# Relations of a four-layer graph network in fp32 matmuls over all 128 rows, and a last node stage with a ring of rows and a store by chunks

## The chip, the cores and the metric

The kernel runs on one core of a Trainium2 chip. Its time is the device time of one execution in microseconds (us). TensorE is called PE here, its weight loads PEld, VectorE DVE, ScalarE ACT, GpSimd POOL, and SyncE, which only issues DMAs, SP.

## The reference, cut to what matters

There are 12500 nodes with 64 features and 200000 edges sorted by their target node, each edge with a relation (9 of them) and 32 attributes. Four layers follow one another, each of the form x = x + f(relu(layernorm(x))).

```python
# layer 0, only its last weights reach the output (h: the normed nodes)
T = jnp.einsum('ne,reo->rno', h, weights[2])            # 18 matrices of 64 x 64
m0 = T[rel, src] + biases[2][rel]                        # added up at src
m1 = T[rel + 9, dst] + biases[2][rel + 9]                # added up at dst
x = x + segment_sum([m0, m1], [src, dst]) / count
# layer 1: mean, max, min and std of h[src] over each dst, three scalings, a matmul, a batch norm
# layer 2: x + segment_sum(h[dst], src)
# layer 3
m = relu(h[src] + edge_attr @ We.T + be)
a = h + segment_sum(m, dst)
x = x + relu(a @ W1.T + b1) @ W2.T + b2
```

In layer 0 a message depends only on the node at which it is added up and on the relation. So its sum is, for each node, the 18 products T of that node, each plus its bias, weighted by the share of the node's edges that have this relation.

## The kernel before, in words

Nodes lie in 98 tiles of 128 (node = 128 a + p for tile a and partition p), in the SBUF arrays X (the running x) and H (the normed h). Fourteen chunks of seven tiles are the unit of the node stages. Edges lie in 128 lanes of 1568. The program is a row of blocks with a barrier between two.

**First blocks (L266 to L1002).** A setup block fills constants on POOL (L295 clears or fills ones_b, then ident, shift and others, each step waited for) and splits indices on DVE (L344 to L376, the last a bf16 copy of ident). A long block follows: DVE sorts the edges by source, POOL gathers blocks of sorted edges by indirect DMA (L643, 98 gathers in 14 chunks behind a ring of two), and DVE counts, chunk by chunk, how many edges of each relation every node has (L780, L783, L789). Between the chunks' counts DVE and ACT do the first layer norm and cut the weights of layer 0 in parts. SP loads x and then the weights into Z (L618 to L624). At c == 11 to 13 ACT and DVE make from them, in bf16, the first, second and third part of each weight (w_00, w_11, w_20) and of the bias (b_parts); the subtractions on DVE are L877, L878, L882 and L884, and the settling of the counts (L810 to L821) stands behind the last of them. One more block corrects the counts by a shift between partitions, done with fp32 matmuls of the matrices shift and wrap (L1012, L1014; four of each written), and makes the weights C of the 18 products for every node.

**Relations (L1096 to L1300).** For tile m:
- POOL splits H of the tile into three bf16 parts h0, h1, h2 in four steps (L1149, L1152, L1155, L1157), each waiting for the one before by a semaphore, and the first for the transposes of tile m - 2.
- PE transposes the parts by two bf16 matmuls with ident_b (L1169) into a PSUM bank; ACT copies 128x256 of it to hT (L1193).
- PE computes 18 x 64 = 1152 products in three banks of 384 columns, each from four bf16 matmuls: the bias parts against ones, and three products of parts (L1183).
- ACT scales nine of the 18 blocks of 64 columns by C (L1203), DVE the other nine (L1236), DVE adds them up for a pair of tiles in four halving steps of 1152, 512, 256 and 128 elements (L1251) and a last one (L1257), and adds the result to X (L1263).
PSUM banks and products have two buffers each. PE writes the transposes of tile m + 1 ahead of the products of tile m. In ACT's queue the copy of tile m + 1 stands before the scalings of tile m. In DVE's queue the halving steps of one pair alternate with the multiplications of the next.

**Edge stages.** Three stages (max and sums of layer 1, sums of layer 2, messages of layer 3) gather a row per edge with POOL's indirect DMAs (L1445, L1895, L2059), add along the lanes and write running sums to DRAM tables r1, r2, r3.

**Node stages.** After each edge stage a node stage fetches, for each node, the row at its last edge. The PNA node stage of layer 1 (L1618) and the one of layer 2 (L1980) are written out chunk by chunk with a ring of four chunks of rows. That of layer 3, gine_nodes, has two chunk buffers and hardware loops: DVE copies seven indices to a window (L1038), POOL gathers by them (L1032), DVE masks the rows and adds H (L2193, L2198), PE transposes (L2234), multiplies by W1 (L2241) and by W2 with the bias as a 65th row (L2247), ACT evacuates between (L2261, L2266), and DVE adds to X (L2205). In DVE's queue the inputs of chunk c + 1 stand before the outputs of chunk c. When this block is done, a last block stores X to out by one DMA (L2284).

The terms of the relations' products before:

```python
terms = ((ones_b[:, :], b_parts), (hT[:, k, 0, :], w_00), (hT[:, k, 0, :], w_11),
         (hT[:, k, 1, :], w_20))
for q, (left, right) in enumerate(terms):
    mm = pe.matmul(bank[3 * k + c][:, 0:384], left, right[:, cols], start=q == 0, stop=q == 3)
```

Of the kernel before, what the change touches and what calls it, by code (L numbers as in the profile page):

```python
# [22 lines left out]
FP32 = mybir.dt.float32  # L23
BF16 = mybir.dt.bfloat16
# [6 lines left out]
P = 128  # L31
# [8 lines left out]
RING = 7  # L40
# [122 lines left out]
def build(nc, x3, srcL, dstL, dstprev, typeL, attrT, w0, w1, b1r, gam, bet,  # L163
          weT, g1T, g1b, g2T, out):
    ctx = ExitStack()
    with ctx:
# [41 lines left out]
        ident_b = sb("ident_b", [P, P], BF16)  # L208
# [19 lines left out]
        def lane_ends(dve, step, seen, gate, same, first_end, chain, work, length):  # L228
# [11 lines left out]
        W, rest_w, B, rest_b = (Z[:, k * 2 * REL * F:(k + 1) * 2 * REL * F] for k in range(4))  # L240
        b_1 = Z[:, 8 * REL * F:9 * REL * F].bitcast(BF16)
        cut_a, cut_v, w_in = sem("cut_a"), sem("cut_v"), sem("rel_w")
# [10 lines left out]
        w_00, w_11, w_20, b_parts = (weights.enter_context(nc.sbuf_tensor(n, [P, 2 * REL * F], BF16))  # L253
                                     for n in ("w_00", "w_11", "w_20", "b_parts"))
        ones_b = weights.enter_context(nc.sbuf_tensor("ones_b", [P, P], BF16))
        with ExitStack() as st:
# [15 lines left out]
            with nc.Block() as block:  # L272
# [8 lines left out]
                def _(pool):  # L281
# [13 lines left out]
                    step(pool.memset(ones_b[:, :], 1.0))  # L295
# [28 lines left out]
                def _(dve):  # L324
# [51 lines left out]
                    step(dve.tensor_copy(ident_b[:, :], ident[:, :]))  # L376
# [222 lines left out]
            with nc.Block() as block:  # L599
                @block.sync  # L600
                def _(sp):
# [45 lines left out]
                def _(dve):  # L647
# [202 lines left out]
                    for c in range(NCH):  # L850
# [15 lines left out]
                        elif c in (8, 9):  # L866
                            spread(dve, normed, c - 8)
                            if c == 9:
                                dve.memset(B, 0.0).then_inc(cut_v, 1)
# [20 lines left out]
                def _(act):  # L890
# [20 lines left out]
                    for c in range(NCH):  # L911
# [8 lines left out]
                        elif c == 11:  # L920
                            act.wait_ge(w_in, 5 * 16)
                            act.activation(w_00[:, :], W, ACT.Copy).then_inc(cut_a, 1)
                            act.activation(b_parts[:, :], B, ACT.Copy).then_inc(cut_a, 1)
                        elif c == 12:
                            act.wait_ge(cut_v, 3)
                            act.activation(w_11[:, :], rest_w, ACT.Copy).then_inc(cut_a, 1)
                            act.activation(b_1, rest_b, ACT.Copy).then_inc(cut_a, 1)
                            act.wait_ge(cut_a, 4)
# [1402 lines left out]
```

## Time and profile before

| | us |
|---|---|
| median of 3 runs | 7409.28 |
| lowest, highest | 7404.77, 7410.34 |
| the profiled execution | 7388.76 |
| its span in the profile | 7387.0 |
| relations, first POOL split to last DVE addition | 740.4 to 1003.3 |
| last node stage, from its first index copy | 7238.5 |

The profile is of one execution. Busy time is the time in which an engine has an instruction at work; the durations of PE and DVE instructions overlap a little with those behind them, so a pace is read from the starts. "Idle before" names what ended a wait. The granted clock (PEclk) is 1.00 at 2.4 GHz and 0.50 at 1.2 GHz. Source lines are those of the kernel before.

### The profile page before, as it was taken

To read this page: it belongs to the slowest core of one execution; us is meant where nothing else is said; L and a number is where in the kernel's file an instruction comes from. 1 tells how busy PE (TensorE), PEld (TensorE's weight loads), DVE (VectorE), ACT (ScalarE), POOL (GpSimd) and SP (SyncE) were. 2 spreads that over 40 slices of the span, in tenths; PEclk is the share of its full clock that TensorE was granted. 3 is DMA by queue.
4 is the path that set the end of the run, shared out by engine and by line. 5 is a ranking of instruction groups with operands and counts; after the bars stand their busy time and mean duration, and the time that the engine had idled before them with its cause. 6 is when DMAs were issued, how large, how long until landed. Compare 5 with 4: busy or idle time off the path is not lost. (4 is left out here: it accounts for less than half of the span.)

```text
span 7387.0 us, 116673 instructions
## 1 busy us (share of the span) xinstructions
PE 2633.8 (36%) x10228; PEld 2012.7 (27%) x10228; DVE 3004.5 (41%) x8400; ACT 572.5 (8%) x2290; POOL 5092.7 (69%) x5491
## 2 busy tenths in 40 slices
PE   0000844444444444610000000000176666666667
PEld 0000424333333333510000000000155555554554
DVE  9986865444444444542222222222332332333322
ACT  0001841000000000230000000000000000000001
POOL 5206657777777777637777777777777777777776
PEclk6555975555555555755555555555555555555555
DMA  1002014444444444312222222222222222222221
GB/s 45 11 19 65 0 45 142 133 128 133 130 130 130 134 128 135 125 45 56 55 55 54 55 55 54 56 54 51 48 71 69 69 68 68 69 68 68 69 68 45
DMA packets 398229, 554.90 MB, mean 75 GB/s; under 512 B 146901, under 2 KB 249299, under 8 KB 396214
## 3 DMA queue, kind: packets, MB, share of 16 engines
q1 hardware_dynamic: 214264, 362.95, 13.6%
q0 software_dynamic: 163968, 180.43, 13.1%
q14 instruction: 871, 7.14, 0.3%
q10 hardware_dynamic: 19104, 4.02, 0.3%
q8 instruction: 22, 0.36, 0.0%
HBM read 217.16 MB, written 326.61 MB: 74 GB/s over the span
## 5 line engine op out<-in xcount | busy, mean ns | idle before, releaser
L1895 POOL DMA_INDIRECT G<-htab,row_src x1526 | 1452.4, 952 | 554.3 <-issue 463.2
L1445 POOL DMA_INDIRECT G<-htab,row_dst x1526 | 1456.6, 955 | 534.2 <-issue 456.6
L2059 POOL DMA_INDIRECT G<-htab,row_dst x1526 | 1451.7, 951 | 465.3 <-issue 464.7
L1932 DVE SCALAR_TENSOR_TENSOR Wo<-Wo,gate_src,G 128x64 f32<-128x64 f32 x1526 | 435.5, 285 | 1468.2 <-DMA G<-htab,row_src 1292.7
L1514 DVE SCALAR_TENSOR_TENSOR Wo<-Wo,gate_dst,bank 128x128 f32<-128x128 f32 x1568 | 537.9, 343 | 1107.9 <-DMA r<-Wo 874.5
L1465 PE MATMUL bank<-G,minus 128*128 128x128 f32 (+1 forms) x1568 | 549.6, 454 | 1102.5 <-DVE Wo L1518 819.5
L2075 PE MATMUL bank<-We,attr 33*128 33x64 f32 x3136 | 770.9, 424 | 0.0
L2075 PEld LDWEIGHTS bank<-We,attr 33*128 33x128 f32 x3136 | 697.5, 325 | 208.9 <-issue 208.9
L1465 PEld LDWEIGHTS bank<-G,minus 128*128 128x128 f32 x1568 | 410.7, 322 | 1206.9 <-issue 885.8
L1309 PE MATMUL bank<-ident,Wo 128*128 128x128 f32 (+1 forms) x4 | 1.4, 414 | 1937.8 <-PEq L1887 1923.9
L2079 PE MATMUL bank<-G,ident 128*128 128x256 f32 (+1 forms) x784 | 469.6, 702 | 533.3 <-DMA G<-htab,row_dst 533.2
L2113 DVE TENSOR_SCALAR D<-bank 128x256 f32<-128x256 f32 x392 | 166.5, 425 | 1185.4 <-PE bank L2079 1077.9
L1518 DVE SCALAR_TENSOR_TENSOR Wo<-Wo,gate_max,bank 128x128 f32<-128x128 f32 x1568 | 535.7, 342 | 6.9 <-issue 5.4
L1309 PEld LDWEIGHTS bank<-ident,Wo 128*128 128x128 f32 (+1 forms) x4 | 0.5, 167 | 1938.4 <-issue 1938.4
L2123 DVE SCALAR_TENSOR_TENSOR Wo<-Wo,gate_dst,D 128x64 f32<-128x64 f32 x1568 | 444.2, 283 | 157.9 <-DVE Wo L2123 10.7
L1466 PE MATMUL bank<-G,ident 128*128 128x128 f32 (+1 forms) x1568 | 497.4, 421 | 0.0
L1466 PEld LDWEIGHTS bank<-G,ident 128*128 128x128 f32 x1568 | 428.6, 333 | 0.0
L2079 PEld LDWEIGHTS bank<-G,ident 128*128 128x128 f32 x784 | 196.3, 311 | 604.2 <-DMA G<-htab,row_dst 599.8
L643 POOL DMA_INDIRECT HY<-src_blocks,src_blk_i x98 | 116.1, 1185 | 351.8 <-DMA src_blocks<-HY 322.2
L1484 ACT ACTIVATE bank<-bank 128x128 f32<-128x128 f32 x784 | 169.3, 260 | 1789.2 <-PE bank L1466 1055.6
L1322 ACT ACTIVATE lasts<-bank 64x128 f32<-64x128 f32 (+1 forms) x3 | 0.9, 309 | 3859.4 <-PE bank L1311 3859.4
L1203 ACT ACTIVATE prod<-bank,C 128x64 f32<-128x64 f32 x882 | 194.3, 329 | 40.2 <-PE bank L1183 40.1
(344 smaller groups left out, 3398.9 us busy)
## 6 DMA issues: line engine op xcount, KB each, us to landing
r<-Wo SPq DMA_DIRECT2D x392, 512.0 KB
GR<-htab ACTq DMA_DIRECT2D x9408, 0.2 KB
GR<-htab SPq DMA_DIRECT2D x6720, 0.2 KB
r<-Wo SPq DMA_DIRECT2D x784, 128.0 KB
G<-htab,row_dst POOLq DMA_INDIRECT x3052
attr<-attrT SPq DMA_DIRECT2D x392, 64.0 KB
G<-htab,row_src POOLq DMA_INDIRECT x1526
X<-x SPq DMA_DIRECT2D x1, 3136.0 KB, 11.2
```

The source lines that it names most:

```text
L1203: act.activation(prod[:, b, k, r, :], bank[3 * k + c][:, o:o + F], ACT.Copy, scale=C[:, bass.ds(m, 1), r:r + 1].rearrange("p a r -> p (a r ...
L1445: pool.indirect_dma_start(G[:, r, k, :], None, htab[0], bass.IndirectOffsetOnAxis(by_dst["row"][:, t:t + 1], 0)).then_inc(gathered[r], 16)
L1465: pe.matmul(to[:, 0:w], minus[:, :], x, start=True, stop=True)
L1466: mm = pe.matmul(to[:, 2 * F:2 * F + w], ident[:, :], x, start=True, stop=True)
L1514: dve.scalar_tensor_tensor(two(Wo[:, b, k, 0:2 * F]), two(before_it[:, 0:2 * F]), by_dst["gate"][:, t], of_k[:, 1:3], ALU.mult, ALU.add).t ...
L1518: dve.scalar_tensor_tensor(two(Wo[:, b, k, 2 * F:4 * F]), two(before_it[:, 2 * F:4 * F]), gate_max[:, t], of_k[:, 0:2], ALU.add, ALU.max). ...
L1895: pool.indirect_dma_start(G[:, r, k, :], None, htab[1], bass.IndirectOffsetOnAxis(by_src["row"][:, t:t + 1], 0)).then_inc(gathered[r], 16)
L1932: dve.scalar_tensor_tensor(Wo[:, b, k, :], before_it, by_src["gate"][:, bass.ds(n * GRP + k, 1)], row, ALU.mult, ALU.add).then_inc(sum_don ...
L2059: pool.indirect_dma_start(G[:, r, k, :], None, htab[2], bass.IndirectOffsetOnAxis(by_dst["row"][:, t:t + 1], 0)).then_inc(gathered[r], 16)
L2075: pe.matmul(bank[b][:, k * F:k * F + F], attr[:, b, k * P:k * P + P], We[:, :], start=False, stop=False)
L2079: mm = pe.matmul(bank[b][:, 0:k * F], ident[:, :], G[:, r, 0:k, :].rearrange("p k f -> p (k f)"), start=False, stop=j is None)
L2123: dve.scalar_tensor_tensor(Wo[:, b, k, :], before_it, by_dst["gate"][:, bass.ds(n * GRP + k, 1)], D[:, q, k, :], ALU.mult, ALU.add).then_i ...
```

## The change

- ident_b, ones_b and the bf16 parts of weights, bias and H are gone, with POOL's split and with ACT's and DVE's steps that made the parts. Instead w_rel holds the fp32 weights on partitions 0 to 63, the bias on partition 64, and zeros from POOL's memset below. SP loads it by one DMA behind that of X.
- hT has 128 partitions in fp32: H transposed on 0 to 63, ones on 64, zeros below, the last two set by DVE once at the start of the relations.
- PE transposes H by one fp32 matmul with ident (64 columns of weights) and makes each bank of 384 products by one fp32 matmul over all 128 rows. Its loop over tiles is written out. ACT copies 64x128 of the transpose.
- gine_nodes is written out chunk by chunk. POOL gathers by end_i directly into a ring of four chunks, waiting for DVE's first step on the chunk four before; the windows are gone. SP stores each chunk of X when its additions are done, and the block of the last store is gone.

```diff
-        w_00, w_11, w_20, b_parts = (weights.enter_context(nc.sbuf_tensor(n, [P, 2 * REL * F], BF16))
-                                     for n in ("w_00", "w_11", "w_20", "b_parts"))
-        ones_b = weights.enter_context(nc.sbuf_tensor("ones_b", [P, P], BF16))
+        w_rel = weights.enter_context(nc.sbuf_tensor("w_rel", [P, 2 * REL * F], FP32))
...
-                    step(pool.memset(ones_b[:, :], 1.0))
+                    step(pool.memset(w_rel[F:P, :], 0.0))
...
-                    step(dve.tensor_copy(ident_b[:, :], ident[:, :]))
...
-                    sp.wait_ge(keys_in, 32)
-                    sp.wait_ge(cut_v, 1)
-                    for h in range(2):
-                        sp.dma_start(W[h * F:h * F + F, :], w0[0:F, :]).then_inc(w_in, 16)
-                    for row in (0, 32, 64):
-                        sp.dma_start(B[row:row + 1, :], w0[F:F + 1, :]).then_inc(w_in, 16)
+                    sp.wait_ge(hz, 1)
+                    sp.dma_start(w_rel[0:F + 1, :], w0).then_inc(w_in, 16)
...
-                            dve.wait_ge(cut_a, 2)
-                            dve.tensor_tensor(rest_w, W, w_00[:, :], ALU.subtract).then_inc(cut_v, 1)
-                            dve.tensor_tensor(rest_b, B, b_parts[:, :], ALU.subtract).then_inc(cut_v, 1)
-                        elif c == 13:
-                            dve.wait_ge(cut_a, 6)
-                            dve.wait_ge(cut_v, 3)
-                            dve.tensor_tensor(w_20[0:F, :], rest_w[0:F, :], w_11[0:F, :], ALU.subtract
-                                              ).then_inc(cut_v, 1)
-                            dve.tensor_tensor(b_parts[64:65, :], rest_b[64:65, :], b_1[64:65, :], ALU.subtract
-                                              ).then_inc(cut_v, 1)
...
-                        tiles(pool, split)
...
                         def transpose(m, k):
-                            pe.wait_ge(hs_ready, m * 4 + 4)
                             wait(pe, hT_ready, m - 1)
-                            pe.sem_inc(pe_passed, 1)
-                            for q in range(2):
-                                mm = pe.matmul(bank[6 + k][:, q * P:q * P + P],
-                                               hp[:, k, q:q + 2, :].rearrange("p q f -> p (q f)"), ident_b[:, :],
-                                               start=True, stop=True)
-                            mm.then_inc(hT_psum, 1)
+                            pe.matmul(bank[6 + k][0:F, 0:P], H[:, m, :],
+                                      ident[:, :], start=True, stop=True).then_inc(hT_psum, 1)
...
                             for c in range(3):
+                                pe.matmul(bank[3 * k + c][:, 0:384], hT[:, k, :], w_rel[:, 384 * c:384 * c + 384],
+                                          start=True, stop=True).then_inc(m_ready, 1)
+                        pe.wait_ge(w_in, 16)
+                        pe.wait_ge(unit_row, 2)
+                        transpose(0, 0)
+                        for m in range(NT):
+                            if m + 1 < NT:
+                                transpose(m + 1, (m + 1) % 2)
+                            products(m, m % 2)
...
-                            act.activation(hT[:, k, :, :].rearrange("p q n -> p (q n)"), bank[6 + k][:, 0:2 * P],
-                                           ACT.Copy).then_inc(hT_ready, 1)
+                            act.activation(hT[0:F, k, :], bank[6 + k][0:F, 0:P], ACT.Copy).then_inc(hT_ready, 1)
...
+                        dve.memset(hT[F:P, :, :], 0.0).then_inc(unit_row, 1)
+                        dve.wait_ge(unit_row, 1)
+                        dve.memset(hT[F:F + 1, :, :], 1.0).then_inc(unit_row, 1)
...
+                        for c in range(NCH):
+                            nodes = slice(c * CH, c * CH + CH)
+                            sp.wait_ge(x_done, c * 2 + 2)
+                            sp.dma_start(out[:, nodes, :], X[:, nodes, :]).then_inc(stored, 16)
+                        sp.wait_ge(stored, NCH * 16)
...
-                        fetch(pool, r3, win, R, win_ready, fetched)
+                        for c in range(NCH):
+                            wait(pool, u, (c - RING) * 2 + 1)
+                            for k in range(CH):
+                                m = c * CH + k
+                                pool.indirect_dma_start(R[:, c % RING, k, :], None, r3,
+                                                        bass.IndirectOffsetOnAxis(end_i[:, m:m + 1], 0)
+                                                        ).then_inc(fetched[c % RING], 16)
...
-        stored = sem("stored")
-        with nc.Block() as block:
-            @block.sync
-            def _(sp):
-                sp.dma_start(out, X[:, :, :]).then_inc(stored, 16)
-                sp.wait_ge(stored, 16)
```

## Rows read from the trace of the kernel before

**Rows 1.** The page: busy time of each engine, and its costliest group of the last edge stage.

```profile
PE 2633.8 (36%) x10228; PEld 2012.7 (27%) x10228; DVE 3004.5 (41%) x8400; ACT 572.5 (8%) x2290; POOL 5092.7 (69%) x5491
...
L2059 POOL DMA_INDIRECT G<-htab,row_dst x1526 | 1451.7, 951 | 465.3 <-issue 464.7
```

**Rows 2.** Windows, 745 to 1003 us: us, engines in the page's order, PEclk, DMA share, GB/s.

```profile
770.00:990.00 220.00, 190.64 (x1184) 105.33 (x1182) 197.72 (x424) 184.98 (x842) 146.36 (x339) 1.00 0.00 0
```

**Rows 3.** Timeline of DVE, relations: start us, us, engine line op out<-in xcount [idle <-releaser].

```profile
765.91 1.45 DVE L1251 TENSOR_TENSOR prod<-prod 128x1152 f32<-128x1152 f32 x1 [0.25 <-ACT prod L1203]
...
770.35 1.46 DVE L1251 TENSOR_TENSOR prod<-prod 128x1152 f32<-128x1152 f32 x1
...
776.33 1.46 DVE L1251 TENSOR_TENSOR prod<-prod 128x1152 f32<-128x1152 f32 x1 [0.24 <-ACT prod L1203]
```

**Rows 4.** Timeline of POOL and PE in the relations.

```profile
906.38 1.14 POOL L1155 CAST hp<-rest 128x64 bf16<-128x64 f32 x1 [0.17 <-POOL rest L1152]
...
908.06 0.27 PE L1169 MATMUL bank<-ident_b,hp 128*128 128x128 bf16 x2 [0.68 <-POOL hp L1157]
```

**Rows 5.** Groups of instructions of the whole span, by line.

```profile
L1980 POOL DMA_INDIRECT R<-r,out_end_i x98 | 97.9, 999 | 32.0 <-issue 29.6 <-PEq L1973 2.5
...
L1032 POOL DMA_INDIRECT R<-r,win x98 | 96.3, 982 | 32.4 <-issue 26.2 <-DVE win L1038 6.2
...
L1169 PE MATMUL bank<-ident_b,hp 128*128 128x128 bf16 x196 | 27.0, 219 | 47.3 <-POOL hp L1157 47.3
...
L2053 POOL MEMSET attr<- 1x2048 f32 x1 | 1.8, 1796 | 9.3 <-POOLq L1973 9.3
```

**Rows 6.** Timeline of DVE at the start.

```profile
9.29 1.79 DVE L344 TENSOR_TENSOR gate_dst<-HY 128x1567 bf16<-128x1567 int32 x1 [9.29 <-DMA dstprev_i<-dstprev]
...
31.38 0.22 DVE L376 CAST ident_b<-ident 128x128 bf16<-128x128 f32 x1
```

**Rows 7.** Timeline of POOL and DVE at the end of the first block.

```profile
704.94 2.11 POOL L643 DMA_INDIRECT HY<-src_blocks,src_blk_i  x1 [0.30 <-issue]
...
710.37 0.39 DVE L780 TENSOR_TENSOR prod<-HY,thr 128x224 f32<-128x224 f32 x1 [2.87 <-DMA HY<-src_blocks,src_blk_i]
...
712.23 1.34 DVE L882 TENSOR_TENSOR w<-Z,w 64x1152 bf16<-64x1152 f32 x1
...
714.98 0.26 DVE L810 CAST got_i<-src_got 128x196 int32<-128x196 f32 x1
```

**Rows 8.** Timeline of POOL and PE at the start of the relations.

```profile
740.40 0.24 POOL L1149 CAST hp<-HY 128x64 bf16<-128x64 f32 x1 [32.08 <-SPq L1139]
...
742.06 0.37 PE L1169 MATMUL bank<-ident_b,hp 128*128 128x128 bf16 x2 [14.05 <-POOL hp L1157]
```

**Rows 9.** Timeline in the PNA node stage: fp32 matmuls and weight loads.

```profile
3105.84 0.35 PEld L1778 LDWEIGHTS bank<-HY,ones 128*128 128x128 f32 x2
...
3106.00 0.92 PE L1778 MATMUL bank<-HY,ones 128*128 128x448 f32 x2
...
3106.75 0.27 PE L1759 MATMUL bank<-ident,R 128*128 128x128 f32 x1
```

**Rows 10.** Timeline of DVE at the end of the relations.

```profile
995.40 1.36 DVE L1251 TENSOR_TENSOR prod<-prod 128x1152 f32<-128x1152 f32 x1 [0.43 <-ACT prod L1203]
...
999.67 2.87 DVE L1251 TENSOR_TENSOR prod<-prod 128x1152 f32<-128x1152 f32 x4
```

**Rows 11.** DMA issues: engine op xcount, KB each, median us to landing.

```profile
htab<-HY SPq DMA_DIRECT2D x14, 224.0 KB, 2.0
out<-X SPq DMA_DIRECT2D x1, 3136.0 KB, 8.8
```

**Rows 12.** Windows: L1012 and L1014, the PNA node stage, the last node stage.

```profile
724.00:726.00 2.00, 2.00 (x7) 0.95 (x6) 1.09 (x2) 0.00 (x0) 0.00 (x0) 1.00 0.00 0
...
3100.00:3165.00 65.00, 55.84 (x322) 46.33 (x321) 43.67 (x164) 28.77 (x69) 35.89 (x35) 1.00 0.26 74
...
7300.00:7365.00 65.00, 58.12 (x180) 34.53 (x178) 13.71 (x35) 17.02 (x30) 49.77 (x51) 0.50 0.14 26
```

More of the change, by code:

```diff
@@ L1022, in _ @@
                     act.activation(col["t0"][:, :], col["deg"][:, :], ACT.Ln, bias=1.0).then_inc(nd_act, 1)
-        def fetch(pool, table, win, R, win_ready, fetched):
-            def one(j, q):
-                pool.wait_ge(win_ready, j * 2 + q + 1)
-                pool.sem_inc(pool_passed, 1)
-                for k in range(CH):
-                    pool.indirect_dma_start(R[:, q, k, :], None, table,
-                                            bass.IndirectOffsetOnAxis(win[:, q, k:k + 1], 0)).then_inc(fetched[q], 16)
-            chunks(pool, one)
-        def window(eng, win, index, j, q, win_ready):
-            eng.tensor_copy(win[:, q, :], index[:, bass.ds((j * 2 + q) * CH, CH)]).then_inc(win_ready, 1)
         def norm(i, table):
@@ L1110, in tmp @@
                     return st.enter_context(nc.sbuf_tensor(unique(name), shape, dt))
-                rest = tmp("rest", [P, F])
-                hp = tmp("hp", [P, 2, 3, F], BF16)
-                hT = tmp("hT", [P, 2, 2, P], BF16)
+                hT = tmp("hT", [P, 2, P])
                 prod = tmp("prod", [P, 2, 2, 2 * REL, F])
                 res = tmp("res", [P, 2, 2, F])
-                def tiles(eng, one):
-                    for k in range(2):
-                        one(k, k)
-                    with eng.Fori(1, NT // 2) as i:
-                        for k in range(2):
-                            one(i * 2 + k, k)
@@ L1125, in ahead @@
-                def ahead(eng, front, back):
-                    front(0, 0)
-                    for k in range(2):
-                        front(k + 1, 1 - k)
-                        back(k, k)
-                    with eng.Fori(1, NT // 2 - 1) as i:
-                        for k in range(2):
-                            front(i * 2 + k + 1, 1 - k)
-                            back(i * 2 + k, k)
-                    front(NT - 1, 1)
-                    back(NT - 2, 0)
-                    back(NT - 1, 1)
@@ L1178, in products @@
                             for c in range(3):
-                                cols = slice(384 * c, 384 * c + 384)
-                                terms = ((ones_b[:, :], b_parts), (hT[:, k, 0, :], w_00), (hT[:, k, 0, :], w_11),
-                                         (hT[:, k, 1, :], w_20))
-                                for q, (left, right) in enumerate(terms):
-                                    mm = pe.matmul(bank[3 * k + c][:, 0:384], left, right[:, cols],
-                                                   start=q == 0, stop=q == 3)
-                                mm.then_inc(m_ready, 1)
-                        ahead(pe, transpose, products)
+                                pe.matmul(bank[3 * k + c][:, 0:384], hT[:, k, :], w_rel[:, 384 * c:384 * c + 384],
[7 more added lines that the diff above has]
+                            products(m, m % 2)
                     @block.scalar
@@ L2207, in outputs @@
                                                   ALU.add).then_inc(x_done, 1)
-                        for q in range(2):
-                            window(dve, win, end_i, 0, q, win_ready)
                         dve.memset(hid[F:F + 1, :, :], 1.0).then_inc(unit_row, 1)
-                        inputs(0, 0)
-                        inputs(0, 1)
-                        outputs(0, 0)
-                        with dve.Fori(1, NCH // 2) as j:
-                            inputs(j, 0)
-                            outputs(j - 1, 1)
-                            inputs(j, 1)
-                            outputs(j, 0)
-                        outputs(NCH // 2 - 1, 1)
+                        inputs(0)
+                        for c in range(1, NCH):
+                            inputs(c)
+                            outputs(c - 1)
+                        outputs(NCH - 1)
                     @block.tensor
```

61 lines of the change are left out of this document (13 added, 48 removed).

## The prediction

> **What bounds the kernel now.** I read the page first [rows 1]: POOL is busy for 69% of the span, and nearly all of that is the row gathers of the three edge stages (the last has 1526 of them at 0.95 us). The change touches none of these, so most of the 7387 us stays. What it can move lies in four places: the end of the first block (to 720 us), the relations (740 to 1003 us), the last node stage (from 7238 us) and the final store.
>
> In the relations I read the windows, then the timeline, then the groups. Over 220 us DVE is busy for 198, PE for 191, ACT for 185 and POOL for 146, with PE's granted clock at 1.00, the 2.4 GHz level [rows 2]. No engine is full, so the question is which one holds the others. The work goes by pairs of tiles, and DVE's 128x1152 addition opens each pair. It starts at 765.91, 770.35 and 776.33 [rows 3]: one pair takes 4.44 us, the next 5.98, and so on in turn, 5.21 on average. Before the long one's end DVE waited for ACT and PE. Behind these stands POOL: a cast takes 1.14 us, and then PE's transposes sit idle for 0.68 us until POOL's last step [rows 4]. In all PE waits 47.3 us for that step [rows 5]. POOL's four operations a tile, with a semaphore after each, are a chain about as long as the tile.
>
> **The change, part by part.**
>
> (a) *Start.* DVE's cast of ident_b goes, 0.22 us on DVE's path [rows 6]. POOL clears 64x1152 of w_rel instead of ones_b; by the 1.8 us for 2048 elements [rows 5] that is about 1.0 us. DVE waits for the input loads until 9.29 us [rows 6], and POOL's start-up of some twenty short steps is over before; without that cover it would cost up to 1.0. Gain 0.2.
>
> (b) *End of the first block.* After the last count DVE does L882 and L884 before its settling steps: 712.23 to 714.98, 2.75 us on the path [rows 7]. They go. L877 and L878 lie before DVE's wait of 2.87 us for the last gathers, so on DVE they were free. But a gather beside them took 2.11 us on POOL [rows 7] where a mean one takes 0.98 [rows 5], and the gathers are what DVE then waits for: 1.1 us. The Trainium skill ("SBUF — State Buffer", section "Who interferes with whom") infers that a tensor_tensor leaves descriptor writing alone; by it this 1.1 would be 0. The row has the long gather right beside two of them, so I keep it. ACT's six casts go too; nothing waits for the copies behind them until after these DVE steps. SP's five loads become one of about 290 KB, issued behind the load of X; nothing is queued behind it on SP and nobody reads it before 740 us. Gain 3.9; bounds 2.7 and 5.
>
> (c) *Start of the relations.* POOL's first split begins at 740.40 and lets the first transpose go at 742.06 [rows 8]. Now the transpose reads H directly, after two memsets of 256 elements on DVE, by L2053's pace at most 0.2 us each [rows 5]. PE's new waits, for the weights and for these memsets, hold only PE's first transpose, for which ACT and DVE would wait. Gain 1.4; bounds 0 and 1.7.
>
> (d) *The relations' pace.* PE had twelve bf16 matmuls and two transposes a tile. Now it has three fp32 matmuls of 384 columns, each of two instructions, and a transpose of two of 128. At the 1.00 clock two fp32 instructions of 448 columns take 0.75 us from the first to what follows [rows 9], 0.84 ns a column: 6 x 0.32 + 2 x 0.11 = 2.15 us a tile, 4.3 a pair. ACT was busy for 185 us over the 42 pairs of the window, 4.4 a pair [rows 2], and its copy of hT shrinks to a quarter of the outputs. DVE keeps its ten operations; with POOL silent, in the last pairs, the same sequence takes from 995.40 to 999.67, 4.27 us [rows 10], beside the 4.44 of the short pair. POOL does nothing. So what is late next is DVE itself, with PE and ACT close behind. Both ends: 4.3 (all three at their own pace) and 5.21 (no gain). I take 4.45, near the pair that the trace shows when POOL holds nobody. 48 steps from pair to pair x (5.21 - 4.45) = 36.5 us; bounds 0 and 44.
>
> A fp32 weight load takes 0.19 us (0.35 for two), and there are 8 a tile. Both loads of L1778 lie inside the 0.75 us of its two matmuls [rows 9], so I cost them at nothing; bare they are 8 x 0.19 = 1.5 us a tile. The Trainium skill ("TensorE: Matmul & The Clock Gate", section "Weight-path perf modes — Fast Weight Load (FWL) and DoubleRow") says that fp32 gets no fast weight load. That speaks against this change; as a result of its own it is the third rival.
>
> (e) *Last node stage.* The ring of four looks like more run-ahead, but POOL is the pace here already: its 98 gathers are busy for 96.3 us with 32.4 idle between, of which only 6.2 are put down to the index copies; the stage at L1980 has this same ring and needs 97.9 + 32.0 [rows 5]. Of its idle 2.5 us are the stage's start, so at most 3.7 can go; I take 2. The chunk stores run beside the gathers, as they do there, and that stage is 1.2 us longer. SP's new waits hold only its own later stores. Gain 2; bounds -1 and 4.
>
> (f) *End.* The store of all of X lands 8.8 us after its issue, a chunk store of 224 KB in 2.0 [rows 11]. The thirteen stores before the last are gone by then, since the chunks come 9 us apart. Gain 6.8; bounds 4 (were the last store to take as long again as such a one, and more) and 7.5 (with the barrier ahead of it).
>
> Sum: 0.2 + 3.9 + 1.4 + 36.5 + 2 + 6.8 = 50.8, **51 us**. The profiled execution took 7388.76 us (span 7387.0), so it would come to 7338. The median of the three runs is 7409.28, 20.5 above it; I carry the 51 over as they are: **7358 us**.
>
> **The rivals.**
>
> *PE, ACT and DVE hold one another up (0.28).* All need 4.3 to 4.45 us a pair, with two buffers and a semaphore between each. The copy of hT stands in ACT's queue behind nine scalings, and PE's products wait for it. For it: so little slack. Against it: the short pair of 4.44 has the same handshakes. At 4.8 a pair the relations give 20 instead of 36.5: 7409 - 34 = 7375 us.
>
> *The clock stays low in the relations (0.05); the slower side.* The place is the three products a tile. At 0.50, the 1.2 GHz level, each instruction takes twice as long, a pair 8.6 us: 48 x (8.6 - 5.2) = 163 us lost where I count 36.5 gained: 7409 - 14 + 163 = 7558 us. It decides once about 12 of the 49 pairs run low (12 x 4.15 = 50, all that I gain). For it: the last node stage is busy on PE for 58 of 65 us at 0.50, while the PNA node stage, busy for 56 of 65, has 1.00 [rows 12]; busy share does not separate them, and half of the new rows hold zeros. Against it: the new forms are 128*128 as in the second of these, and at 724 to 726 us L1012 and L1014, fp32 with shift matrices that are nearly all zeros, run at 1.00 [rows 12].
>
> *Weight loads come to light (0.02).* A tile takes 2.15 + 1.5 = 3.65 us, a pair 7.3: 48 x 2.1 = 101 lost, 7409 - 14 + 101 = 7496 us. Against it is L1778's row.
>
> *POOL's split was not what held the pairs (0.05).* They stay near 5.21: only 14 us, 7395 us. Against it stand PE's 47.3 us of waits.
>
> The forecast itself has 0.60.
>
> **How the numbers follow.** A measurement of this kernel can tell some 0.2% (15 us) from no change. Faster by more: 0.60 + 0.28 + half of the last rival, 0.91. Within it: the other half, 0.02. Slower: 0.05 + 0.02 = 0.07. The range: the best pace adds 7 and the other upper bounds 3 to the 51, which gives 7348; 8 more for a shift of level between executions (the profiled one stands 20 off the others, which spread over 5.6), 7340. Upwards it takes in the first rival with 5 of margin, 7380.
>
> **What would show it.** In the changed profile: pairs 4.3 to 4.6 us apart and the relations over near 961 us; the clock at 1.00 there and 0.32 us between PE's instructions; DVE's settling straight behind its last count; the last store landing 2 us after its issue. I am wrong if the clock in the relations is below 1.00, if the pairs stay above 5, or if the gathers of an edge stage change their pace.

## The result and the profile after

| | before | after |
|---|---|---|
| median, us | 7407.02 (4 runs, 7401.93 to 7410.34) | 7350.88 (4 runs, 7344.56 to 7356.85) |
| the profiled execution, us | 7388.76 | 7356.85 |
| its span, us | 7387.0 | 7355.1 |

The ratio is 0.9923, 95% interval 0.9910 to 0.9935: 56 us faster. The profiled execution of before lies 13 us under the lowest of its four other runs; a second profile of the same relations code (in the second experiment) points to why, so differences are given against both.

The forecast of 7358 lies 7 us from the result, inside the range, but the sum behind it does not hold in its parts. First the windows of the kernel after (us; busy time of PE, PEld, DVE, ACT and POOL with their instructions; PEclk; DMA share; GB/s), the first to be read against [rows 2], the last, which holds the last node stage and the end, against [rows 12]:

```profile
770.00:990.00 220.00, 214.30 (x687) 107.36 (x686) 196.28 (x443) 181.84 (x868) 0.00 (x0) 0.99 0.00 0
770.00:940.00 170.00, 170.00 (x546) 85.11 (x546) 151.66 (x342) 142.93 (x683) 0.00 (x0) 1.00 0.00 0
...
7300.00:7365.00 65.00, 46.72 (x143) 28.10 (x143) 10.01 (x22) 13.18 (x23) 31.39 (x32) 0.56 0.13 38
```

POOL does nothing in the relations, as foreseen, but PE went from 191 to 214 of 220 us, and in the stretch that ends well before the relations do (at 989.4) it is busy for 170.00 of 170. It is the pace now. The timeline of DVE, beside [rows 3]:

```profile
766.80 1.36 DVE L1152 TENSOR_TENSOR prod<-prod 128x1152 f32<-128x1152 f32 x1 [0.38 <-ACT prod L1104]
...
771.79 1.36 DVE L1152 TENSOR_TENSOR prod<-prod 128x1152 f32<-128x1152 f32 x1 [0.37 <-ACT prod L1104]
...
776.78 1.36 DVE L1152 TENSOR_TENSOR prod<-prod 128x1152 f32<-128x1152 f32 x1 [0.38 <-ACT prod L1104]
```

The pairs come 4.99 us apart, every one alike, where 4.45 was forecast. What PE does in that time, in the timelines of its matmuls and of its weight loads, here one tile:

```profile
767.73 0.43 PE L1071 MATMUL bank<-ident,HY 128*64 128x128 f32 x2
768.09 2.20 PE L1079 MATMUL bank<-w_rel,hT 128*128 128x384 f32 x6
770.22 0.43 PE L1071 MATMUL bank<-ident,HY 128*64 128x128 f32 x2
```

```profile
767.73 0.19 PEld L1071 LDWEIGHTS bank<-ident,HY 128*64 128x64 f32 x2 [0.55 <-issue]
768.09 1.59 PEld L1079 LDWEIGHTS bank<-w_rel,hT 128*128 128x128 f32 x6 [0.17 <-issue]
770.22 0.19 PEld L1071 LDWEIGHTS bank<-ident,HY 128*64 128x64 f32 x2 [0.55 <-issue]
```

A tile is 2.49 us of PE without a gap (767.73 to 770.22): 0.36 for the two instructions of the transpose (expected 0.22) and 2.13 for the six of the products (expected 1.93). The rows of the loads stand beside it: L1071's first load starts with its own matmul and not ahead of it, and so does the first load of L1079 behind.

At the end of the first block, POOL's gathers and DVE, beside [rows 7]:

```profile
700.73 3.59 POOL L633 DMA_INDIRECT HY<-src_blocks,src_blk_i  x1 [0.30 <-issue]
704.63 0.94 POOL L633 DMA_INDIRECT HY<-src_blocks,src_blk_i  x1 [0.30 <-issue]
```

```profile
709.77 0.39 DVE L770 TENSOR_TENSOR prod<-HY,thr 128x224 f32<-128x224 f32 x1 [3.87 <-DMA HY<-src_blocks,src_blk_i]
...
710.85 0.85 DVE L779 TENSOR_REDUCE src_got<-prod 128x21 f32<-128x672 f32 x1
711.74 0.26 DVE L800 CAST got_i<-src_got 128x196 int32<-128x196 f32 x1
```

The settling starts at 711.74, straight behind the last count, 3.2 us earlier. The 2.11 us gather is a plain one of 0.94 now, but the long one before it, beside DVE's scan of 3.41 us, takes 3.59 us (3.25 before), and the last count starts only 0.6 us earlier. How long that gather takes depends on where it falls beside the scan: it ends 4.17 us after the scan's start in this profile and 4.15 in that of before, and in experiment 4, which has the same first block, it takes 3.26 us. And the end (DMA issues, then DVE), beside [rows 11]:

```profile
out<-X SPq DMA_DIRECT2D x14, 224.0 KB, 1.9
```

```profile
7352.38 0.35 DVE L2119 TENSOR_TENSOR X<-X,bank 128x192 f32<-128x192 f32 x1 [0.86 <-PE bank L2155]
```

From the end of this last addition to the end of the span there are 2.4 us; before, the same addition (L2205) began at 7377.11 and took 0.35, and 9.5 us followed. Last, groups of the whole span, beside [rows 1, 5]:

```profile
L1349 POOL DMA_INDIRECT G<-htab,row_dst x1526 | 1439.7, 943 | 829.6 <-issue 457.2 <-POOLq L1004 318.8 <-PE bank L1370 33.2
L1963 POOL DMA_INDIRECT G<-htab,row_dst x1526 | 1441.7, 945 | 465.5 <-issue 464.3 <-PE bank L1983 0.9 <-PE bank L1988 0.3
L2097 POOL DMA_INDIRECT R<-r,end_i x98 | 97.4, 994 | 32.0 <-issue 29.6 <-POOLq L1209 2.5
```

The gathers of the edge stages, which the change does not touch, take 943 to 945 ns instead of 951 to 955. The prediction named just this as a sign of being wrong. The first gather or row of each stage, before and after: maximum's edges 1040.8 and 1026.9, its nodes 3016.8 and 3013.0, layer 2's edges 3235.2 and 3232.5, its nodes 5167.3 and 5153.1, messages 5306.1 and 5290.9, last nodes 7239.5 and 7213.9, last gather 7364.3 and 7339.9. So the edge stage of the maximum got 10.1 us longer, layer 2's 11.5 and the messages' 10.4 us shorter.

### The profile page after: what moved, and what is told of

Read it like the earlier page. It is cut to its first block and busy times, and to the rows that moved or that the text cites. A ratio compares the mean times of both kernels' runs of the same rounds, so it can differ in the third digit from the quotient of the medians.

```text
span 7355.1 us, 113628 instructions
## 1 busy us (share of the span) xinstructions
PE 2655.1 (36%) x9640; PEld 2011.8 (27%) x9640; DVE 2987.7 (41%) x8380; ACT 555.7 (8%) x2284; POOL 4888.3 (66%) x5099
## 5 line engine op out<-in xcount | busy, mean ns | idle before, releaser
L1079 PE MATMUL bank<-w_rel,hT 128*128 128x384 f32 x588 | 216.8, 506 | 0.0
```

Source lines behind the costliest of these rows:

```text
L1079: pe.matmul(bank[3 * k + c][:, 0:384], hT[:, k, :], w_rel[:, 384 * c:384 * c + 384], start=True, stop=True).then_inc(m_ready, 1)
```

## The experiments

**1 and 2: each half alone.** First the kernel after with the last node stage and the one store of before:

```diff
-            RING = 4
+            win = tmp("win", [P, 2, CH], I32)
...
-                        for c in range(NCH):
-                            wait(pool, u, (c - RING) * 2 + 1)
...
+                        fetch(pool, r3, win, R, win_ready, fetched)
...
+                sp.dma_start(out, X[:, :, :]).then_inc(stored, 16)
```

> The changed kernel with the last node stage and the single store as before. The changed kernel gained 56 us, but the relations' pairs only went from 5.21 to 4.99 us apart (11 us), and all gathers after the relations take 0.944 us instead of 0.952. Theory A (POOL's compute steps in the relations leave every later gather 8 ns slower, and they are gone): gathers at 0.944, 14 us at the relations and the first block and 25 to 36 us from the gathers of the later stages, so 7357 to 7368 us. Theory B (the gathers' 8 ns are a difference between the profiled executions and not the code's): the gathers are the same in both kernels on one chip, and the time is near 7393 us. Theory C (the last stage's ring changes the gathers): gathers at 0.952 here, 7393 us.

Measured 7367.84 us, ratio 0.9934 (0.9920 to 0.9948), pairs 4.99 apart, the edge gathers 943 to 945 ns: 49 us of the 7417 that the kernel before took on this chip. That is theory A; B and C are out.

The second is the opposite: the kernel before with the ring, the gathers by end_i and the store by chunks (the same diff, the other way round).

> The kernel before with only the last node stage written out, its ring of four and the store by chunks. Theory A: gathers stay at 0.952 and the gain is the last store's 7 us and 1 to 2 us of the stage's start, 7398 us. Theory B: the same 7398 us. Theory C: gathers at 0.944 and 35 us or more gained, 7365 us or less.

Measured 7405.88 us, ratio 0.9987 (0.9978 to 0.9996): 10 us by the ratio, 11 by the medians. The gathers of layer 2 and of the messages take 955 ns, so the ring does not make them faster (theory C). The two halves add up to 59, near the 56 of both. Its relations are those of before, word for word, yet the timeline of DVE shows another rhythm than [rows 3]:

```profile
801.48 1.40 DVE L1251 TENSOR_TENSOR prod<-prod 128x1152 f32<-128x1152 f32 x1 [0.39 <-ACT prod L1203]
...
807.04 1.40 DVE L1251 TENSOR_TENSOR prod<-prod 128x1152 f32<-128x1152 f32 x1 [0.38 <-ACT prod L1203]
...
812.61 1.40 DVE L1251 TENSOR_TENSOR prod<-prod 128x1152 f32<-128x1152 f32 x1 [0.39 <-ACT prod L1203]
```

Every pair takes 5.57 us, not 4.44 and 5.98 in turn (5.21). The next stage's first gather comes at 1058.4 instead of 1040.8, 17.6 us, and 48 x 0.36 = 17.3. That is the distance of the profiled execution of before to its other runs (7388.76 against 7402 to 7410). So the same relations code was seen in either rhythm, and I take 5.57 for the one of the usual times; the executions of before at 7402 to 7410 were not profiled, so this part is inferred. The last node stage takes 124.9 us from its first gather to its last, with the ring as without it (124.8).

**3, 5, 6, 7, 12: why do gathers in untouched stages get faster?** The kernel after, with POOL work put back ahead of or beside the relations; nobody reads what it makes.

```diff
+                        pool.tensor_copy(scr_b[:, :], H[:, 0, :]).then_inc(scr_s, 1)
+                        pool.wait_ge(scr_s, 1)
+                        pool.tensor_tensor(scr_f[:, :], H[:, 0, :], scr_b[:, :], ALU.subtract).then_inc(scr_s, 1)
+                        pool.wait_ge(scr_s, 2)
```

> The changed kernel with two small POOL instructions (a cast of 128x64 to bf16 and a subtraction, of the kind of the old split) done once at the start of the relations into tiles that nothing reads. Theory A, if having run such an instruction once is enough: every gather after it takes 0.952 us again, and the time is 20 to 36 us above the changed kernel, 7371 to 7387 us. Theories B and C, or A if the number of such steps matters: gathers at 0.944, the same time as the changed kernel, 7351 us.

Measured 7364.55 us, ratio 0.9927 (0.9914 to 0.9941); the later gathers 946 to 947 ns. In the first block of this same profile, ahead of the two steps, the plain gathers have a median of 947 ns, where the profile of the kernel after has 944 in both places. So there are two levels, 944 and 947 ns, which whole executions take (experiments 4 and 10, the same kernel, have 947 and 944), and the question is by how much the later gathers stand above the first block's: by nothing here. One such pair of steps does nothing to them. The time is 14 us above the 7351, but on this chip the kernel before is 10 above too, and the ratio is that of the kernel after (0.9923).

Then the old split of four steps a tile, in full, in its loop (experiment 5) and written out (experiment 6), and the loop with its waits but without the four steps (experiment 7):

```diff
+                        for k in range(2):
+                            split(k, k)
+                        with pool.Fori(1, NT // 2) as i:
+                            for k in range(2):
+                                split(i * 2 + k, k)
```

> The changed kernel, and beside its fp32 relations POOL does its old split of H (four steps a tile, in its hardware loop, paced by the transposes as before) into tiles that nothing reads. Theory A2 (the POOL program of the old relations is what makes every later gather 8 ns slower): gathers of the edge stages at 0.952 to 0.957 where the first block's are at 0.944 to 0.947, the two sum stages 10 us longer each, and the max stage, which was 8 to 10 us shorter with the old relations, shorter again. Theory D (it is something of the bf16 relations on PE, ACT or DVE): gathers stay at 0.944 to 0.947. For the relations: DVE's addition of 128x1152, 1.36 us now, goes back to 1.40 to 1.46 if POOL's steps hold DVE up; the pairs stay near 4.99 while PE is the pace. In sum under A2 15 to 25 us above the changed kernel, under D 0 to 5.

> As the run before it, but POOL's steps are written out for all 98 tiles, without a loop. Theory A2a (the compute steps, by their number, slow the later gathers): gathers at 0.952 to 0.957 as there. Theory A2b (POOL's hardware loop does it): gathers at 0.944 to 0.947.

> The changed kernel with POOL's loop of 48 passes over the tiles alone, with its semaphore waits and increments and without any compute step. Theory A2a: gathers at 0.944 to 0.947 and the time of the changed kernel. Theory A2b: gathers at 0.952 to 0.957 and some 15 to 20 us more.

Measured 7380.18 (0.9962, 0.9948 to 0.9976), 7378.08 (0.9962, 0.9950 to 0.9975) and 7355.15 us (0.9930, 0.9913 to 0.9946). The pairs are 4.99 apart in all three, and DVE's addition of 128x1152 stays at 1.36 us. Two things of the first text did not come: the stage of the maximum did not get shorter (1989 us), and the time is 29 us above the kernel after, not 15 to 25. The group of layer 2's gathers in each, in this order:

```profile
L1826 POOL DMA_INDIRECT G<-htab,row_src x1526 | 1455.1, 954 | 554.6 <-issue 464.4 <-POOLq L1529 88.9 <-DVE Wo L1863 1.2
```

```profile
L1823 POOL DMA_INDIRECT G<-htab,row_src x1526 | 1452.6, 952 | 554.1 <-issue 463.4 <-POOLq L1526 88.9 <-DVE Wo L1860 1.8
```

```profile
L1818 POOL DMA_INDIRECT G<-htab,row_src x1526 | 1441.1, 944 | 554.4 <-issue 463.1 <-POOLq L1521 88.9 <-DVE Wo L1855 2.4
```

So the split's steps themselves, done while nobody waits for them, make each of the 3052 gathers of layer 2 and of the messages 8 to 10 ns longer: 24 to 31 us, and the runs, on one chip, differ by 23 to 25. (Up to 3 of the 10 ns in experiment 5 are the level: its first block's median is 947, that of experiments 6 and 7 is 944.) Neither the loop nor its waits do it. What it is about the steps experiment 12 asked, with the subtraction writing bf16, the one form that experiment 3 lacked:

```diff
-                 scr_b, scr_f, scr_s = tmp("scr_b", [P, F], BF16), tmp("scr_f", [P, F]), sem("scr")
+                 scr_b, scr_f, scr_s = tmp("scr_b", [P, F], BF16), tmp("scr_f", [P, F], BF16), sem("scr")
```

> The kernel after with one cast (fp32 to bf16) and one subtraction on POOL ahead of the relations, as in the third experiment, but the subtraction now writes bf16 instead of fp32 (its result is read by nobody). The eight steps of the fixed split left the later gathers at 952 to 955 ns, one cast and one fp32 subtraction left them at 944 to 947. Theory of the form: the subtraction that writes bf16 is what they share, so this one instruction brings the later gathers to 952 ns or more, and the time to some 7375 us. Rival (it takes the sequence or the number of steps): the gathers stay at 943 to 947 ns and the time at 7350 to 7365 us.

Measured 7363.63 us (0.9927, 0.9907 to 0.9947), later gathers 946 to 947 ns, with 947 in its first block: the form alone is not it. (The "fixed split" of its text is experiment 11, reported below.)

**4: the transpose in one instruction.**

```diff
-                            pe.matmul(bank[6 + k][0:F, 0:P], H[:, m, :],
-                                      ident[:, :], start=True, stop=True).then_inc(hT_psum, 1)
+                            pe.transpose(bank[6 + k][0:F, 0:P], H[:, m, :], ident[:, :]).then_inc(hT_psum, 1)
```

> The changed kernel with H transposed by PE's transpose operation, one instruction of 128 columns, in place of an fp32 matmul of two. In the changed kernel a tile takes PE 2.495 us, back to back: 2.13 for the six product instructions and 0.36 for the two of the transpose, where 0.11 each were expected, so weight loads show around them. Theory P (PE's own sequence is the pace of the relations): a tile falls by one transpose instruction, 0.15 to 0.2 us, the pairs stand 4.6 to 4.7 us apart and 14 to 18 us go: 7333 to 7337 us. Theory H (the handshake of PE, ACT and DVE is the pace): the pairs stay at 4.9 to 5.0 and the time at 7351 us, with PE waiting.

Measured 7320.96 us, ratio 0.9871 (0.9856 to 0.9886), with the pairs 4.28 and some 4.34 us apart in turn, 4.31 on average. Theory P holds, but its size was half of what came: 30 us below the kernel after by the medians, which are from two chips, and 29 (experiment 10) to 38 by the ratios. In the traces the next stage's first gather comes at 993.4 and 994.2 (experiments 4 and 10) against 1026.9, and 48 x (4.99 - 4.31) = 33. The timelines of PE's matmuls and loads, of its repetition (experiment 10):

```profile
805.01 0.27 PE L1071 MATMUL bank<-ident,HY 128*64 128x128 f32 x1
805.29 2.17 PE L1078 MATMUL bank<-w_rel,hT 128*128 128x384 f32 x6
807.30 0.27 PE L1071 MATMUL bank<-ident,HY 128*64 128x128 f32 x1
807.41 0.49 PE L1078 MATMUL bank<-w_rel,hT 128*128 128x384 f32 x1
```

```profile
804.69 0.11 PEld L1071 LDWEIGHTS bank<-ident,HY 128*64 128x64 f32 x1
805.26 1.59 PEld L1078 LDWEIGHTS bank<-w_rel,hT 128*128 128x128 f32 x6 [0.46 <-ACT hT L1094]
806.98 0.11 PEld L1071 LDWEIGHTS bank<-ident,HY 128*64 128x64 f32 x1
```

Now the transpose's load lies 0.32 us ahead of its matmul, under the last product, and the products follow the transpose by 0.11 us (807.30 to 807.41) where nobody waits; six products take 2.01 us, or 1.94 in the tiles where nobody waits (803.07 to 805.01). The experiment takes away an instruction and moves a load in one step, so it shows what the two together cost, and not the share of each. What sets the pace then is DVE:

```profile
770.00:940.00 170.00, 169.72 (x554) 92.48 (x553) 170.00 (x397) 159.11 (x792) 0.00 (x0) 1.00 0.00 0
```

DVE is busy for 170.00 of 170 us. The Trainium skill ("TensorE: Matmul & The Clock Gate", section "Terms") gives TensorE on this chip a transpose mode that is 4 times faster for fp32. The trace agrees as to the kind: one instruction in place of two, and 0.11 us in place of 0.36 where PE waits for nothing, a factor of 3.

**8: are the zero rows needed?** The same products, over the 65 rows that hold anything:

```diff
-                                pe.matmul(bank[3 * k + c][:, 0:384], hT[:, k, :], w_rel[:, 384 * c:384 * c + 384],
+                                pe.matmul(bank[3 * k + c][:, 0:384], hT[0:F + 1, k, :], w_rel[0:F + 1, 384 * c:384 * c + 384],
```

> The changed kernel with the products taken over the 65 rows that hold weights and bias, not over 128 rows with zeros; everything else as it is. Theory K (the clock granted in the relations depends on the rows that the instruction spans, zeros or not): the granted clock falls towards 0.50 in the relations, a tile takes PE 4.3 to 5.0 us, the pairs 8.6 to 10 us, and the time is 170 to 240 us above the changed kernel. Theory L (busy share is enough for the clock, the zero rows do nothing): the clock stays at 1.00, pairs at 4.99, the time of the changed kernel.

Measured 7575.60 us, ratio 1.0228 (1.0210 to 1.0245). Its window and the timeline of DVE:

```profile
770.00:940.00 170.00, 170.00 (x287) 76.11 (x287) 82.11 (x179) 78.78 (x360) 0.00 (x0) 0.50 0.00 0
```

```profile
805.98 1.36 DVE L1152 TENSOR_TENSOR prod<-prod 128x1152 f32<-128x1152 f32 x1 [1.01 <-ACT prod L1104]
...
815.49 1.36 DVE L1152 TENSOR_TENSOR prod<-prod 128x1152 f32<-128x1152 f32 x1 [1.01 <-ACT prod L1104]
```

PE is busy without a gap, as in the kernel after, but at 0.50, the 1.2 GHz level, and a pair takes 9.51 us. The 63 rows of zeros add nothing to any sum and are worth 225 us. Theory K holds: what the forecast's second rival feared for the changed kernel is what happens to it without the zeros. With PE busy all the time in both kernels (170.00 of 170 us), the number of rows of the products is all that differs between them. Numbers of rows between 65 and 128 were not tried.

**9 and 10: the longer edge stage of the maximum.** It takes 1986 us from first edge gather to first node row in the kernel after (1984 to 1992 in all with the new relations), 1976 and 1978 with the old. Experiment 4 with an unused identity in bf16 in its old place, so that later tiles stand where they stood before, as far as this tile moves them, beside experiment 4 as it was, on one chip:

```diff
+         ident_b = sb("ident_b", [P, P], BF16)
```

> The kernel after with its transposes done by the array's transpose operation, and with the identity in bf16 (256 B in each partition, read by nobody) kept, so that every later tile stands at the address it had in the kernel before. Theory of the addresses: the edge stage of the maximum takes 1976 to 1979 us again instead of 1988 (first edge gather to the first node row's start), and the time is some 10 us below the same kernel without the identity. Rival (the stage's length follows something else, such as its phase against its transfers): the stage stays within 2 us of 1988 and the two times are within 3 us.

> The kernel after with its transposes done by the array's transpose operation, once more, for a comparison on one chip with the version that keeps the identity. Both theories: 7318 to 7325 us, pairs 4.33 us apart, the edge stage of the maximum 1988 us; the fastest version of the study beside its neighbour.

Measured 7316.07 (0.9880, 0.9864 to 0.9897) and 7320.55 us (0.9884, 0.9868 to 0.9901); the stage 1985.6 and 1984.0. The 256 bytes do nothing to it. Both stages lie a little under the 1988 us of the texts, and the times are 4.5 apart, more than the 3 that the rival had; but the intervals lie over one another, and the stage, the thing asked for, is longer with the identity, not shorter.

**11: was it POOL that held the pairs before?** The kernel before, with the split done for tiles 0 and 1 only:

```diff
-                            wait(pool, hT_psum, m - 1)
...
-                        tiles(pool, split)
+                        for k in range(2):
+                            split(k, k)
...
-                            pe.wait_ge(hs_ready, m * 4 + 4)
+                            if isinstance(m, int) and m < 2:
+                                pe.wait_ge(hs_ready, m * 4 + 4)
```

> The kernel before with POOL's cast and subtraction done for the first two tiles of the relations only; the other 96 tiles' transposes read the same two parts again (left out: the split of those 96 tiles). Theory that POOL's chain of cast, subtraction and handshake held the pairs: they come 4.3 to 4.5 us apart instead of 5.21 or 5.57, PE stops waiting for POOL, the later gathers take 944 ns instead of 952 to 958, and the time is some 48 x 1.1 = 53 us for the pairs and some 20 for the gathers below the kernel before: about 7330. Rival (the buffers' handshake between PE, DVE and ACT held them): pairs 4.8 to 5.0, about 7355. Rival (neither): pairs stay at 5.2 or more, and only the gathers' 20 us come: about 7385.

Measured 7347.31 us, ratio 0.9924 (0.9908 to 0.9941). The timeline of DVE, and layer 2's gathers:

```profile
796.03 1.35 DVE L1252 TENSOR_TENSOR prod<-prod 128x1152 f32<-128x1152 f32 x1
...
800.44 1.36 DVE L1252 TENSOR_TENSOR prod<-prod 128x1152 f32<-128x1152 f32 x1
...
804.71 1.36 DVE L1252 TENSOR_TENSOR prod<-prod 128x1152 f32<-128x1152 f32 x1
```

```profile
L1896 POOL DMA_INDIRECT G<-htab,row_src x1526 | 1452.6, 952 | 556.1 <-issue 464.1 <-POOLq L1599 90.8 <-DVE Wo L1933 1.2
```

The pairs come 4.34 apart (8.68 for two): POOL's chain alone held the old ones, and 48 x (5.57 - 4.34) = 59 us is the whole of the 57 gained on this chip (7404.65). The gathers' 20 us, which the text expected too, did not come: with eight steps instead of 392 they still take 952 to 955, over 944 in the first block. This kernel has the old relations on PE, ACT and DVE as well, and no version has those without any POOL step, so whether the eight steps do it or something else of the old relations is not shown. And this stage of the maximum takes 1973 us. So neither POOL's work nor the rhythm before it is what makes it long.

## Why the prediction was right, and where its sum was not

The result is in the range and on the forecast side. Its parts, in the order of the prediction; "profiled" is against the profiled execution of before, "usual" against the profile of experiment 2, whose 5.57 rhythm goes with the usual times (its own end and last stage are those of the kernel after, so (e) and (f) are the same in both). The profile of experiment 2 is of the 947 level and that of the kernel after of the 944 one: 3 ns x 3052 = 9 of the 31 us in its column are the level, and without them its sum is 52.

| term | forecast | measured |
|---|---|---|
| (a) start | 0.2 | nothing to be seen: the gather of 647.76 us comes at 647.80 |
| (b) end of the first block | 3.9 | 3.1 |
| (c) start of the relations | 1.4 | 1.1 |
| (d) pace of the relations | 36.5 | 10.6 profiled, 27.8 usual |
| edge stage of the maximum | 0 | -10.1 profiled, -8 usual |
| later edge gathers | 0 | 22 profiled, 31 usual |
| (e) last node stage | 2 | -1.2 |
| (f) end | 6.8 | 7.2 |
| sum | 51 | 33 profiled (31.9 measured), 61 usual (56 measured) |

- **(b)** L882 and L884 were worth what their rows said. The 1.1 us for the gather was only half there in this pair of profiles. The gather of 2.11 us did fall to 0.94 with L877 and L878 gone (2.11 in all three profiles with them, in none of the eleven without; ACT did nothing beside it), so those did stretch it, against what the Trainium skill infers of tensor_tensor ("SBUF — State Buffer", section "Who interferes with whom"). But the gather before it, beside the scan, took 0.34 us longer; of the 1.1, 0.6 was left, and the start of the settling 0.1 less than 2.75 + 0.6 made. That is one draw of a spread: the settling starts at 714.98 to 715.92 in the three profiles with the old first block and at 709.96 to 711.81 in the eleven with the new one, 3.2 to 6.0 us earlier, and the forecast's 3.9 lies inside.
- **(c)** The two memsets took 0.27 us each, where I put 0.2 as the most; the first product reached DVE at 741.19, 4.2 us earlier than before (745.43), and 3.1 of these are (b), as PE's first matmul of the block that corrects the counts has it (716.43 against 719.56). That block was 0.4 us slower (its last DVE step at 736.87 against 739.61), so the start of the relations itself gave 1.5, where 1.4 was forecast.
- **(d) is the step that failed, as a size.** "I take 4.45": it is 4.99. The mechanism stood: experiment 11 shows that POOL's split held the pairs. What failed is "What is late next is DVE itself". PE was, by "I cost them at nothing" for the loads and by 0.11 us for an instruction of the transpose: 2.49 us a tile instead of 2.15. The rows of the loads suggest how: they lie under an instruction of 384 columns, but around the two short ones of each tile they start only with their own matmul. That the loads are what costs the 0.34 us is read from these rows; experiment 4 shows only that it goes with the two-instruction transpose. The rate from [rows 9] held for the wide instructions (0.32 us each forecast, 1.94 to 2.01 us for six in experiment 10). The Trainium skill's sentence that fp32 gets no fast weight load ("TensorE: Matmul & The Clock Gate", section "Weight-path perf modes — Fast Weight Load (FWL) and DoubleRow") fits: L1079's loads take 190 ns each, those of bf16 products in experiment 2 took 98. Third rival: its mechanism was there, as far as the rows tell, at 0.34 us a tile and not its 1.5. First rival: 4.8 was near in size, but no handshake did it. With the two-instruction transpose gone, the same handshakes let a pair through in 4.31 us (experiment 4), DVE's own pace, which is what the forecast of 4.45 described.
- **The old pace was not 5.21 either**, in most executions. I read the rhythm of one execution as that of the kernel and carried 51 us over "as they are", although that execution stood 20 us off the median. Those 20 us were a sign: 17 of them fit 48 x 0.36 in the stage that the change rewrites. So (d) was worth 28 us against the median and not 10.6, if the other executions had the rhythm of 5.57. The level of the gathers is a second difference between executions, and a rival for a part of the 20: experiment 4's profile, at 947, took 7330.98 us, its other three executions 7318 to 7321.
- **A term was missing**: POOL's compute steps cost some 8 ns on each of 3052 later gathers, 24 us. I argued "The change touches none of these, so most of the 7387 us stays". It makes good what (d) lacked, so that the number came out near for a reason that the prediction did not have: that was luck.
- **The stage of the maximum**, 8 to 10 us longer, was missing too. It does not follow the gathers: with these at 944 (after, 1986 us) or at 956 ns (experiment 5, 1989 us) it is as long, and there DVE waits 856 us (after) and 852 us (experiment 5) for its stores of Wo. The cause stays open. Not the 256 bytes of ident_b (experiment 9), not POOL's steps (5, 6), not the rhythm (4 and 11 have the same). What the versions with 1973 to 1978 us share is the old relations code as a whole, with its other tiles; other addresses than those that 256 bytes move, and the code ahead of the stage, were not tried.
- **(e)** "At most 3.7 can go; I take 2": nothing went. POOL's idle time in the stage is 32.0 us after and 32.4 before, so the 6.2 us put down to the index copies lay in gaps that are there in any case, 29.6 of them "issue" now, 26.2 before. **(f)** held.
- **Clock**: at 1.00 as forecast, with zeros in half of the rows. Experiment 8 puts the price of the rival near what I gave: 225 us above the kernel after, where 163 + 36.5 = 200 was forecast.
- **The range**: its lower end counts 3 us for the upper bounds of (b), (c), (e) and (f); they add up to 4.1.

The best version measured is experiment 4 (9 and 10 are its like): 7316 to 7321 us, 0.987 to 0.988 of the kernel before.

## What to carry to other kernels

A pace read from one profiled execution may be one of several rhythms of the same code: if that execution stands off the median, look for the difference in the stage that you are about to change. In fp32, take the cost of short instructions on PE from the distances between starts over a whole tile, and try the transpose operation for the transpose; before you take an engine off a stage, ask what its work there does to its own later instructions. Where a contraction has fewer than 128 rows, try it padded with zeros and read the granted clock.

## What the runs showed of the hardware

- PE, busy without a gap in both, was granted 1.00 for fp32 products over 128 rows, 63 of them zeros, and 0.50 for the same products over 65 rows (experiment 8; +225 us).
- After the split's 392 steps on POOL (experiments 5 and 6, 2 and before), indirect gathers take 951 to 957 ns, and so they do with 8 steps in the old relations (experiment 11); with none, or with one cast and one subtraction (3 and 12), 943 to 947. Ahead of these steps, in the first block, the plain gathers have a median of 944 or 947 ns in all 14 profiles. In the nine profiles without the steps the gathers of layer 2 keep that median, in the five with them theirs is 5 (experiment 5) to 8 ns above it. That the steps cause it is shown by 6 against 7; by what means is open, and so is how many of them it takes.
- Two fp32 instructions for a transpose of 128 columns take 0.36 us between wide ones, one transpose operation 0.11 where nobody waits, with its load (0.11 us) 0.32 us ahead of it (experiment 10).
- A gather beside DVE's scan of 3.41 us took 3.59 us, the next one, beside the reduction behind the scan, 0.94 (after). A gather beside two subtractions of 128x1152 on DVE took 2.11 us (before).
